# Layer two's aggregation on three bf16 parts, with VectorE's work rearranged around it

### What does this kernel compute?

```python
h = layernorm(x)
for W, b, g, be in (layer one, layer two):
    xw = h @ W
    agg = segment_sum(norm[:, None] * xw[row], col) + (dis * dis)[:, None] * xw + b
    h = relu(layernorm(agg) * g + be) + h        # with nan_to_num around each step
x1 = x + h
x2 = layernorm(x1)
logits = x2 @ gate_w + gate_b
top 2 of 16 experts, softmax weights
y = x2 + sum(weight * expert(x2))
out = x1 + layernorm(y) * gamma + beta
```

### What does the change do?

Layer two also uses the three bf16 parts. The combining matmuls of tile k - 1 stand at step 9 of tile k in layer two (before: step 4), and stay at step 7 in layer one. `split` is cut in `take_rest` and `take_low`, and in layer two both stand inside `choose`. Every seat from the third row tile on stands inside `finish_tile`, between the folding marks and the wait for ScalarE's mark (before: only the last one did). x1 plus beta moves from VectorE to GpSimd, with a semaphore of its own, which VectorE waits for before it writes x1 again. `count` is not in the diff.

```diff
@@ -94,7 +94,7 @@
 RARE = 6
 HALVED, HALF_TILES = (23, 24, 25), 13
 UPS_IN_TIME, UPS_LATE, DOWNS_LATE = (12, 13, 14, 15, 6), (7, 8, 9, 10, 11, 5), (5, 6, 12)
-PARTS, SPLIT_LAYERS = 3, 1
+PARTS, SPLIT_LAYERS = 3, 2
 
 
 
@@ -302,7 +302,7 @@
         tab_ready = [sem(f"tab_ready{q}") for q in range(2)]
         firsts = [sem(f"firsts{k}") for k in range(2)]
         seconds = [sem(f"seconds{k}") for k in range(2)]
-        cells_blank, half_in = sem("cells_blank"), sem("half_in")
+        cells_blank, half_in, x1_kept = sem("cells_blank"), sem("half_in"), sem("x1_kept")
         loaded = [sem(f"loaded{k}") for k in range(ARING)]
         ov_high, ov_left, ov_mid = sem("ov_high"), sem("ov_left"), sem("ov_mid")
         ov_ps, ov_ready, fold_ready, combined, agg_read = (
@@ -543,9 +543,19 @@
                 pool.affine_select(out=live[:, :], in_=live[:, :], compare_op=ALU.is_gt, fill=0.0, base=LAST,
                                    pattern=[[0, 1]], channel_multiplier=-1).then_inc(routing, 1)
                 pool.wait_ge(unplaced_out, 16)
+                pool.wait_ge(small_in, 16 * 11)
+
+                def keep_x1(r):
+                    pool.wait_ge(xt_used, r + 1)
+                    pool.tensor_tensor(x1_rows[:, NT - 1 - r, :], x1s, beta[:, :], ALU.add).then_inc(x1_kept, 1)
+
+                for r in range(2):
+                    keep_x1(r)
                 for r in range(NT):
                     d = NT - 1 - r
                     m = P if d < NT - 1 else LAST
+                    if r + 2 < NT:
+                        keep_x1(r + 2)
                     pool.wait_ge(slot_ready, r + 1)
                     for k in range(2):
                         pool.indirect_dma_start(
@@ -788,10 +798,13 @@
                         dve.wait_ge(combined, k - 1)
                     dve.tensor_tensor((fold_bits if in_parts(k) else fold)[:, k % 2, 0:w], reach[:, 0:w], reach[:, 1:w + 1], ALU.subtract).then_inc(fold_ready, 1)
 
-                def split(k):
+                def take_rest(k):
 
                     dve.wait_ge(ov_high, k + 1)
                     dve.tensor_tensor(ov_rest, ov_bank(k), ov_parts[:, k % 2, 0, :], ALU.subtract).then_inc(ov_left, 1)
+
+                def take_low(k):
+
                     dve.wait_ge(ov_left, k + 1)
                     dve.wait_ge(ov_mid, k + 1)
                     dve.tensor_tensor(ov_parts[:, k % 2, 2, :], ov_rest, ov_parts[:, k % 2, 1, :], ALU.subtract).then_inc(ov_ready, 1)
@@ -825,6 +838,8 @@
                         dve.wait_ge(z_ready, i + 1)
                         r = i - NT
                         dve.wait_ge(xt_in[r % 2], 16 * (r // 2 + 1))
+                        if r >= 1:
+                            dve.wait_ge(x1_kept, r)
                         dve.tensor_tensor(x1s, z, xt[:, r % 2, :], ALU.add).then_inc(xt_used, 1)
                         dve.wait_ge(xt_used, r + 1)
                         link(dve.bn_stats(stats[:, 1, :], x1s))
@@ -835,10 +850,9 @@
                             dve.wait_ge(x2_out[r % XRING], 16 * (r // XRING))
                             dve.wait_ge(x2_turned, r - XRING + 1)
                         dve.tensor_scalar(x2[:, r % XRING, :], x1s, small[:, 1, 0:1], small[:, 1, 2:3], ALU.subtract, ALU.mult).then_inc(x2_ready, 1)
-                        dve.tensor_tensor(x1_rows[:, d, :], x1s, beta[:, :], ALU.add)
                         dve.wait_ge(x2_ready, r + 1)
 
-                def choose(r):
+                def choose(r, nxt=None):
 
                     d = NT - 1 - r
                     dve.wait_ge(logit_ps, r + 1)
@@ -847,12 +861,16 @@
                     link(dve.max(tops[:, :], logit[:, :]))
                     did(dve.tensor_copy(best[:, :, d], tops[:, 0:2]))
                     link(dve.max_index(top_at[:, :], tops[:, :], logit[:, :]))
+                    if nxt is not None:
+                        take_rest(nxt)
                     link(dve.tensor_scalar(which[:, :], top_at[:, 0:2], EXPERTS - 1.0, None, ALU.min))
                     link(dve.tensor_tensor(one[:, r % 2, :, :], eids[:, :].rearrange("p (a e) -> p a e", a=1).to_broadcast([P, 2, EXPERTS]),
                                            which[:, :].rearrange("p (a e) -> p a e", e=1).to_broadcast([P, 2, EXPERTS]), ALU.is_equal))
                     if d == NT - 1:
                         link(dve.tensor_scalar(one[:, r % 2, :, :], one[:, r % 2, :, :], live[:, 0:1], None, ALU.mult))
                     dve.tensor_tensor(both[:, r % 2, :], one[:, r % 2, 0, :], one[:, r % 2, 1, :], ALU.add).then_inc(chosen, 1)
+                    if nxt is not None:
+                        take_low(nxt)
                     dve.wait_ge(chosen, r + 1)
                     if r >= 1:
                         dve.wait_ge(rank_ps, r)
@@ -876,26 +894,26 @@
                 for k in range(2 * VT):
                     q, t = order(k)
                     nxt = k + 1 if k + 1 < 2 * VT else None
-                    if in_parts(k):
-                        split(k)
+                    if not (q == 1 and done_at(1, order(k - 1)[1]) and i - NT >= 2):
+                        take_rest(k)
+                        take_low(k)
                     if not done_at(q, t):
                         folding(nxt)
                     for d in done_at(q, t):
                         dve.wait_ge(combined, k + 1)
                         r = i - NT
-                        finish_tile(q, d, i, nxt, r - 2 if r == NT - 1 else None)
+                        finish_tile(q, d, i, nxt, r - 2 if r >= 2 else None)
                         nxt = None
                         if r == 1:
                             dve.wait_ge(routing, 9)
-                        if 2 <= r < NT - 1:
-                            seat(r - 2)
                         if r >= 1:
-                            choose(r - 1)
+                            choose(r - 1, k + 1 if k + 1 < 2 * VT else None)
                         i += 1
                 seat(NT - 2)
                 choose(NT - 1)
                 seat(NT - 1)
                 dve.wait_ge(slot_ready, NT)
+                dve.wait_ge(x1_kept, NT)
                 dve.wait_ge(total_ps, 1)
                 dve.tensor_scalar(g["totals"][:, :], bank(5, 0, EXPERTS), P - 1.0, None, ALU.add).then_inc(v, 1)
 
@@ -1268,7 +1286,7 @@
                     for s in range(NT):
                         if k in HALVED and s == HALF_TILES:
                             pe.wait_ge(loaded[place_of(k)], 16 * loads_of(k))
-                        if s == (7 if in_parts(k - 1) else 4):
+                        if s == (9 if order(k - 1)[0] else 7):
                             combine(k - 1)
                         if q == 0 and t >= 4:
                             if s == 8:
```

### What does the profiler show before the change?

How to read it: one execution, slowest core, us unless ns; L and a number is a source line. 1 busy time by engine, 2 the same in 40 slices (tenths; PEclk the granted TensorE clock), 3 DMA queues, 4 the chain that set the end, 5 groups by cost and what they waited for, 6 DMA issues and landing times. The chain is left out here.

```text
span 1574.4 us, 19792 instructions
## 1 busy us (share of the span) xinstructions
PE 1135.8 (72%) x6518; PEld 965.8 (61%) x6518; DVE 726.9 (46%) x2077; ACT 398.4 (25%) x905; POOL 584.0 (37%) x634
## 2 busy tenths in 40 slices
PE   4343534544332135999999989999999937999986
PEld 3222322443221124888888868888888826999985
DVE  8443533322111110444444443777777763545546
ACT  3302433223131100222222221111111112333346
POOL 5676666566666673000000000111111123555544
PEclk9999999966555566999999989999999968999998
DMA  7995000300000011333333204644544445222217
GB/s 244 373 392 224 1 1 0 126 1 1 1 1 1 1 47 56 145 134 126 126 126 126 84 1 157 198 161 162 176 148 164 162 143 193 74 71 71 73 59 245
DMA packets 80163, 180.80 MB, mean 115 GB/s; under 512 B 29042, under 2 KB 58364, under 8 KB 74044
## 3 DMA queue, kind: packets, MB, share of 16 engines
q1 hardware_dynamic: 48792, 151.67, 26.9%
q0 software_dynamic: 19776, 15.76, 3.8%
q10 hardware_dynamic: 11492, 12.07, 2.4%
HBM read 122.12 MB, written 57.33 MB: 114 GB/s over the span
## 5 line engine op out<-in xcount | busy, mean ns | idle before, releaser
L491 POOL DMA_INDIRECT weights_by_cell<-w_cell,cell x391 | 388.4, 993 | 206.1 <-issue 185.8
L1294 PE MATMUL ps<-x_rows,w 128*128 128x256 f32 x1250 | 288.6, 384 | 40.9 <-issue 40.9
L1294 PE MATMUL ps<-w 128*128 128x256 f32 x1300 | 300.4, 384 | 1.1 <-ACT w L945 1.1
L551 POOL DMA_INDIRECT token_and_home_of_slot<-pair,slot_id x50 | 49.6, 992 | 630.0 <-DVE slot_id L870 621.8
L1294 PEld LDWEIGHTS ps<-x_rows,w 128*128 128x128 f32 x1250 | 237.3, 193 | 74.7 <-issue 43.8
L1294 PEld LDWEIGHTS ps<-w 128*128 128x128 f32 x1300 | 242.7, 191 | 32.8 <-ACT w L945 2.6
L1092 PE MATMUL ps<-key_part,pick 128*128 128x256 f16 x196 | 54.8, 375 | 129.6 <-DVE layer L685 85.7
L685 DVE TENSOR_TENSOR layer<-ps,w 128x1024 bf16<-128x1024 f32 x70 | 85.0, 1218 | 89.2 <-remote 71.7
L1480 PEld LDWEIGHTS ps<-xt,w1s 128*128 128x128 f32 x880 | 106.8, 192 | 4.9 <-issue 2.2
L1492 PE MATMUL ps<-w,hidt 128*128 (+1 forms) x464 | 109.8, 379 | 0.0
L1480 PE MATMUL ps<-xt,w1s 128*128 128x128 f32 x880 | 107.2, 275 | 1.8 <-issue 1.8
(11 more groups left out here) (248 smaller groups left out, 1466.3 us busy)
## 6 DMA issues: line engine op xcount, KB each, us to landing
w<-weights_by_cell SPq DMA_DIRECT2D x46, 1600.0 KB
weights_by_cell<-w SPq DMA_DIRECT2D x26, 1600.0 KB
w<-in_L_ffn_w_dram SPq DMA_DIRECT2D x32, 512.0 KB, 9.7
weights_by_cell<-w_cell,cell POOLq DMA_INDIRECT x391
w<-in_x_dram ACTq DMA_DIRECT2D x1, 3072.0 KB
hot<-in_x_dram ACTq DMA_DIRECT2D x24, 128.0 KB
normalised_rows<-hot ACTq DMA_DIRECT2D x24, 128.0 KB, 5.2
out_dram<-w SPq DMA_DIRECT2D x24, 128.0 KB
```

What stands on the lines that cost most here:

```text
L491: pool.indirect_dma_start(adj[:, :], bass.IndirectOffsetOnAxis(ap=cell[0:m, c:c + 1].bitcast(U32), axis=0), w_cell[0:m, n, half * CH + j:h ...
L551: pool.indirect_dma_start(home[:, :], bass.IndirectOffsetOnAxis(ap=slot_id[0:m, k, d:d + 1].bitcast(U32), axis=0), pair[0:m, k, d, :], Non ...
L1294: mm = pe.matmul(bank(k % 2, 0, D), ring[:, place_of(k), s * P:(s + 1) * P], tab[q][:, s, :], start=(s == 0), stop=(s == NT - 1))
```

### How long did it take before?

| | before |
|---|---|
| median of three runs | 1576.61 us (1569.83 to 1577.87) |
| profiled execution, its own time | 1576.16 us |
| its span | 1574.4 us |
| TensorE matmuls busy | 1135.8 us (72%) |
| TensorE weight loads busy | 965.8 us (61%) |
| VectorE busy | 726.9 us (46%) |
| ScalarE busy | 398.4 us (25%) |
| GpSimd busy | 584.0 us (37%) |
| layer two, instructions from 990 to 1130 us | 545 step instructions of L1294, 65 combining ones of L1234 |
| L802 of layer two (first operation of each row tile) | first at 963.8 us, last at 1271.4 us |

### What was predicted before the run?

A loop through VectorE's choice and TensorE's count and combination was taken to bound layer two at 14.0 us a round; +24 us in 22 tiles, +1.6 us first round, about -1 us last gave 1602 us, range 1590 to 1611 us.

### Faster or slower?

The kernel now needs 1.4% more time.

| | before | after |
|---|---|---|
| median of all runs | 1578.21 us (1569.83 to 1585.26) | 1599.26 us (1591.53 to 1614.2) |
| ratio after / before | | 1.0138, 95% interval 1.0102 to 1.0175 |
| profiled execution, its own time / its span | 1576.16 / 1574.4 us | 1598.66 / 1596.9 us |
| last row tile of layer one begins | 933.7 us | 930.3 us |
| first row tile of layer two begins | 963.80 us | 962.57 us |

What follows compares the result with a forecast made beforehand.

Steps and rivals of the forecast that it cites:

- The combination moves behind the count, and that closes a loop through both engines.: Layer two: combination at step 9 follows the count at step 6, which waits for the previous round's L855; round 14.0 us.
- VectorE ends its choice 11.0 us after its first operation.: Layer two, VectorE: L855 ends at about 11.0 us, against 12.15 us after L802 before the change.
- TensorE's part is 1.22 + 0.47 + 1.16 us and 0.2 us of hand-offs, the round 14.0 us.: Layer two: two steps and transposes 1.22, one more step 0.47, bf16 combination 1.16, hand-offs 0.2, after VectorE's 11.0 us.
- +24 us in 22 tiles: Layer two: rounds 1.1 us over 12.89 us in the 22 tiles with a count ahead of the combination.
- The first round starts 1.6 us later: Start of layer two: the first round starts five steps later, less two savings, +1.6 us.
- two savings: Start of layer two: gains from the bf16 combination, 0.30 us a tile, taken off the first round's five-step delay.
- The last round gives back about 1 us: End of layer two: the last round has no count ahead of the combination, about -1 us.
- About 1571 us if TensorE stays the bound: Layer two: VectorE reaches L855 1.5 us earlier than worked out; 7.5 us less, 1.6 us given back at the start.
- the other side: Whole kernel: the change ends not slower; chances 0.06 faster by over 0.5%, 0.09 within 0.5%.
- the 7.5 us of the shorter combination: Layer two, TensorE: combination 1.16 us in bf16 instead of 1.46 us, 0.30 us for each of 25 tiles.

### Why was the prediction right?

The prediction was 1602 us, 25 us slower, range 1590 to 1611 us. Measured were 1599.26 us and a ratio of 1.0138. The main cause: the combining matmuls of layer two were moved to step 9, behind the count of expert choices at step 6, and the count waits for the end of VectorE's choice of experts. So VectorE's choice, the count, the combination and VectorE's next row tile follow each other in a loop. TensorE stood 25.4 us in 21 such waits and 1.3 us in one more, and the round (from one row tile of VectorE to the next) grew from 12.89 to 14.03 us.

- "The combination moves behind the count, and that closes a loop through both engines." Held, and shown by two kernels that differ in one number each. The changed kernel with the count moved to step 10 took 1578.67 us, 0.9988 of the kernel before; the kernel before with only the combination moved to step 9 took 1611.37 us, 1.0181 of it. Two rounds of the change itself (from 1114.18 and from 1156.05 us) say the same: there one small operation of the choice took 0.16 us instead of 0.41 us, the choice ended 10.80 us after the round's start instead of 11.06 us, and the round took 13.78 us.
- The Trainium skill, page "TensorE: Matmul & The Clock Gate", part 2 ("What happens when you issue a matmul"), step-by-step, says that matmuls stay in program order and that only weight loads are pulled ahead. By that rule the steps and the combination can't pass a count that waits, and the trace agrees: the combination started at 1070.83 us, though the third bf16 part, its last input, had been written at 1069.45 us.
- "VectorE ends its choice 11.0 us after its first operation." Measured 11.06 us. The wait of 1.14 us for ScalarE's mark is gone, x1 plus beta is gone, and the subtraction put 0.43 us back.
- "TensorE's part is 1.22 + 0.47 + 1.16 us and 0.2 us of hand-offs, the round 14.0 us." Measured 1.22 + 0.44 + 1.15 us and 0.16 us, the round 14.03 us. "+24 us in 22 tiles": the 22 rounds that hold such a wait took 307.00 us, and 283.03 us in the kernel before, 24.0 us more.
- "The first round starts 1.6 us later": measured 2.2 us from layer one's last row tile. Five steps at 0.47 us less two savings of 0.30 us are 1.75 us and not 1.6, and the kernel before with the combination moved alone had 2.4 us there. So of the two savings only 0.25 us shows in these traces; why, no run separates. "The last round gives back about 1 us": it took 12.05 us against 12.39 us, so it gave back 0.34 us. These two terms were off, by 0.6 and 0.7 us. The parts of the trace from layer one's end on sum to 25.9 us more (2.17 + 23.48 + 0.25); the span of the profiled execution is 22.5 us longer, as its layer one ended 3.4 us earlier, which is scatter (below), and the medians lie 21 us apart. The total carries such scatter, so that it came within 3 us of 1602 us says less for the prediction than the length of the round does.
- "About 1571 us if TensorE stays the bound" was the price of the other side, for the case that VectorE ends its choice 1.5 us earlier than worked out. It ended it 0.06 us later, and no run here has that case. The changed kernel with the count behind the combination shows what the prediction left out: the combination waits for the third bf16 part as well, and VectorE writes that behind the choice, 11.39 us after its first operation. With 0.10 us to the combination, 1.14 us of combination and 0.11 us back to VectorE this second loop is 12.74 us, which is what was measured, and not 12.89 - 0.30 = 12.59 us. From layer two's first to last row tile that kernel gained 3.4 us (304.18 against 307.57 us) instead of the 7.5 us of the shorter combination, it lost 2.2 us ahead of the first, and it was as fast as before within the interval. The changed kernel with the combination back at step 4 had rounds of 13.14 to 13.17 us, as VectorE waited 0.43 us for ScalarE's mark and wrote the third part later still; it took 1585.91 us, 1.0007 of the kernel before. So the shorter combination brought no gain that the times resolve, at step 9 or at step 4.

### What carries over to other kernels?

Before a piece of work is moved within an in-order queue, look at what it passes. Follow every wait that now stands ahead of it back to its source, and add up the loop through both engines; if the sum is over the pace of the busiest engine, the round is the sum. An engine that is busy without gaps can be turned into one that waits by a single constant, and work that is cut from an engine with slack (here VectorE: with only the seats and x1 plus beta moved, its wait for TensorE grew from 0.54 to 1.81 us and the round stayed at 12.89 us) gives nothing until the loop runs through it.

### What did the runs show of the hardware?

- A gap between matmuls can hide in the modelled end. With the count behind the combination, TensorE's wait of 0.16 us for the third bf16 part, once in a round, stood in no idle figure; it was seen by the distance of two starts (0.60 against 0.44 us).
- A VectorE operation on two elements for each partition (the clamp of the chosen indices) took 0.41 us in most rounds of the kernel before and 0.17 us in those of the kernel with the change's seats and x1 plus beta but layer two in f32. In the slow cases a DMA issue on GpSimd was in its second half (GpSimd 1051.05 to 1052.02 us, VectorE's operation 1051.58 to 1051.99 us), and both ended within 0.03 us of each other; in the quick case the issue had begun 0.20 us earlier (1053.59, the operation at 1053.79 us) and the operation passed through.
- The Trainium skill, page "SBUF — State Buffer", section "SBUF: two separate sides", says that VectorE and GpSimd share a pair of ports under an exclusive lock, which the first of them holds for its whole instruction. The slow cases of that VectorE operation fit a lock; the quick ones, begun inside an issue, don't fit a lock over the whole of what the profile shows as the issue. Two rounds of the kernel after were quick (0.16 us) though the operation began 0.52 us into an issue of 0.97 us, so where the hold begins is open, and no run here separated it from other causes.
- The 0.24 us of the slow case lengthen the round only where VectorE's choice sets it: the kernel after had 13.78 us in those two rounds against 14.03 us, while the kernel before had 12.89 us in a quick round (from 988.71 us) too.
- GpSimd's addition of 128x256 f32 took 0.73 us against VectorE's 0.42 us, and VectorE's operations beside it kept their length (the statistics of 128x256 at 0.43 us in both kernels).
- Executions differ ahead of the layers: the last write of edge weights into cells was issued between 605.4 and 626.4 us in the six traces. This scatter is near the size of the effect, so the length of the round, the same to 0.02 us in most rounds of a trace, tells more than one total time.
